# Attention and feed-forward layer on one core: divided segment chains joined in pairs, another table of projection steps for the first batch, and 20 more exponential blocks on VectorE

## The edit

Three things. First, the second half of a segment's chain is done once for two segments: each segment's division and subtraction stay, the even one writes rows 0 to 63 and the odd one rows 64 to 127, and squares, sums, power, scaling, transpose and the wait for the store come once per pair, over 128 rows. The scaling is one instruction in place of two, four smaller stores follow a pair, and a batch's last pair is finished in the first segment of the next batch. Second, in the bodies of the first batch the 8 "a" steps lie in segments 0 to 6 by the table A_FIRST in place of segments 0 to 3, with the splitting and the stores moved with them and the normalization in segment 7 in place of 3. Third, `shared(k)` allows blocks in the first segment of later batches and one in segments 3, 5 and 7 of each turn, and counts a step of the first batch as lighter: 170 blocks in place of 150.

```diff
+    A_FIRST = [(2, 3, 4, 6, 8, 10, 12, 13), (0, 1, 2, 4, 6, 8, 10, 12)]
...
-        return (3 * NB + 14 if body < GP - 1 else BODY - 4)
+        return (BODY - 8 if body < GP - 1 else BODY - 4)
...
-            put("a", body + NC, A_TURN if turn else [part(i + (body == 0)) for i in range(A_STEPS)])
+            put("a", body + NC, A_TURN if turn else [part(p) for p in (range(A_STEPS) if b else A_FIRST[body > 0])])
...
-    S_LINKS, E_LINKS, P_LINKS = 6, 2, 4
+    S_LINKS, S_BOTH, E_LINKS, P_LINKS = 4, 2, 2, 4
+    SEG_PAIRS = ALL_SEGS // 2
...
-        if k % (GP * SEGS) == 0 or k == ALL_SEGS - 1 or (turn and seg >= 3):
+        if k in (0, ALL_SEGS - 1):
             return 0
+        if turn and seg >= 3:
+            return {3: 1, 5: 1, 7: 1}.get(seg, 0)
...
-        return 2 if sum(light.get(step, 4) for step in steps) <= 2 and not normed else 1
+        return 2 if sum(light.get(step, 4 if b else 2) for step in steps) <= 2 and not normed else 1
...
+            def attention_store(body, segments):
+                sp.wait_ge(seg_done, body * SEGS + segments[-1] + 1)
+                for at in segments:
+                    group, tc = group_of(body, at), place_of(body, at)[1]
+                    for h in range(2):
+                        rows, row = slice((group * 2 + h) * VD, (group * 2 + h + 1) * VD), (at % 2) * 64 + h * 32
+                        sp.dma_start(attn_scr[body // GP:body // GP + 1, rows, tc * CH:(tc + 1) * CH].rearrange("o d (q t) -> q (o d) t", q=2),
+                                     seg_o[row:row + 32, :]).then_inc(seg_stored, DMA)
...
+                    if b > 0 and gp == 0:
+                        e_modulation(b - 1)
+                        attention_store(body - 1, (SEGS - 2, SEGS - 1))
+                        sp.wait_ge(seg_stored, b * (GP * SEGS * 2 * DMA))
...
-                if b < B - 1:
-                    sp.wait_ge(seg_stored, (b + 1) * (GP * SEGS * DMA))
...
-                    pool.wait_ge(seg_ms_done, body * SEGS + s + 1)
-                    nc.gpsimd.tensor_tensor(seg_rs[:, :], seg_ms[:, :], neg_half[0:64, :], ALU.pow).then_inc(seg_rs_done, 1)
+                    k = body * SEGS + s
+                    if k % 2 and k < ALL_SEGS - 1 or k == ALL_SEGS - 2:
+                        rows = slice(0, P if k % 2 else 64)
+                        pool.wait_ge(seg_ms_done, k // 2 + 1)
+                        nc.gpsimd.tensor_tensor(seg_rs[rows, :], seg_ms[rows, :], neg_half[rows, :], ALU.pow).then_inc(seg_rs_done, 1)
...
+                k = body * SEGS + s
+                rows, many = (slice(0, P), 2) if k % 2 else (slice(0, 64), 1)
+                dve.wait_ge(seg_rs_done, k // 2 + 1)
+
+                V.tensor_tensor(seg_n[rows, :, :, :].rearrange("p m q d -> p q m d"), seg_d[rows, :, :].rearrange("p (q m) d -> p q m d", q=2),
+                                seg_rs[rows, :].rearrange("p (q m o) -> p q m o", q=2, o=1).broadcast_to([rows.stop, 2, NQ // 2, VD]), ALU.mult).then_inc(s_chain_n, 1)
+                dve.wait_ge(s_chain_n, k // 2 + 1)
+
+                dve.wait_ge(seg_stored, k // 2 * (4 * DMA))
+                V.transpose(seg_o[rows, :], seg_n[rows, :, :, :].rearrange("p m q d -> p (m q d)")).then_inc(seg_done, many)
...
-                        if u % NB == 5 and seg % (GP * SEGS) > 0:
+                        if u % NB == 5 and seg > 0:
 
                             for j in range(shared(seg)):
                                 share_read(seg, j)
-                            segment_norms((seg - 1) // SEGS, (seg - 1) % SEGS)
+                            if seg % 2 == 0 or seg == ALL_SEGS - 1:
+                                segment_norms((seg - 1) // SEGS, (seg - 1) % SEGS)
```

More of the change, by code:

```diff
@@ L105, in adaln_diff_attention @@
     LAST = B * GP - 1
+    ALL_SEGS = B * GP * SEGS
     def close(first):
@@ L165, in steps_of @@
         return at
-    S_LINKS, E_LINKS, P_LINKS = 6, 2, 4
+    S_LINKS, S_BOTH, E_LINKS, P_LINKS = 4, 2, 2, 4
+    SEG_PAIRS = ALL_SEGS // 2
     D_UNIT, D_BEHIND, D_SECOND, D_LINKS = 6, 14, (10, 13), 5
-    ALL_SEGS = B * GP * SEGS
     def shared(k):
@@ L245, in adaln_diff_attention, with splits @@
     Q = CH // 2
-    SPLITS = {1: (0,), 2: (1, 2), 3: (3,)}
+    def splits(body, s):
+        if body < GP - 1:
+            first = 1 if body else 2
+            return (s - first,) if first <= s < first + 4 else ()
+        return {1: (0,), 2: (1, 2), 3: (3,)}.get(s, ())
     M_LINKS = 2 + 4 + M_BOUNDS + 1 + P_LINKS
@@ L312, in adaln_diff_attention @@
         seg_w = sb("seg_w", [P, CH // 32, VD])
[L313 to L318, removed]
+        seg_w2 = sb("seg_w2", [P, CH // 32, VD])
+        seg_d = sb("seg_d", [P, CH // 32, VD])
+        seg_sq = sb("seg_sq", [P, CH // 32, VD])
+        seg_ss = sb("seg_ss", [P, CH // 32])
+        seg_ms = sb("seg_ms", [P, CH // 32])
+        seg_rs = sb("seg_rs", [P, CH // 32])
+        seg_n = sb("seg_n", [P, CH // 64, 2, VD])
+        seg_o = sb("seg_o", [P, CH // 2])
         seg_a = sb("seg_a", [32, CH // 32, 2 * VD])
-        seg_o = sb("seg_o", [32, CH])
         d_y = sb("d_y", [P, 2 * CH])
@@ L690, in _ @@
                             sp.dma_start(subln_sb[h * VD:(h + 1) * VD, :], subln.rearrange("(d o) -> d o", o=1)).then_inc(subln_loaded, DMA)
+                    if b > 0 and gp == 0:
+                        e_modulation(b - 1)
+                        attention_store(body - 1, (SEGS - 2, SEGS - 1))
+                        sp.wait_ge(seg_stored, b * (GP * SEGS * 2 * DMA))
                     if 0 < b < B - 1:
-                        if gp == 0:
-                            e_modulation(b - 1)
                         e_loads(b - 1, gp)
                     elif b == B - 1 and gp < 2:
-                        if gp == 0:
-                            e_modulation(b - 1)
                         e_loads(b - 1, 2 * gp)
@@ L705, in _ @@
                         if b < B - 1:
-                            for i in SPLITS.get(s, ()):
+                            for i in splits(body, s):
                                 a_store_qk(body + NC, b + 1, gp, i)
-                            if s == 4:
+                            if s == (7 if body < GP - 1 else 4):
                                 a_store_v(body + NC, b + 1, gp)
@@ L726, in _ @@
                             tc = (body - LATE) * 2 + s // 4 - 1
-                            sp.wait_ge(seg_stored, (body * SEGS + s) * DMA)
+                            sp.wait_ge(seg_stored, (body * SEGS + s) * 2 * DMA)
                             e_loads(b, tc)
@@ L741, in _ @@
                             group_maxima(b, gp * 2 + 3, 1)
-                        sp.wait_ge(seg_done, body * SEGS + s + 1)
-                        if body * SEGS + s == ALL_SEGS - 1:
+                        k = body * SEGS + s
+                        if k == ALL_SEGS - 1:
+                            sp.wait_ge(seg_done, k + 1)
                             break
-                        group, tc = group_of(body, s), place_of(body, s)[1]
-                        sp.dma_start(attn_scr[bass.ds(b, 1), bass.ds(group * 32, 32), tc * CH:(tc + 1) * CH].rearrange("o p t -> p (o t)"),
-                                     seg_o[:, :]).then_inc(seg_stored, DMA)
+                        if k == ALL_SEGS - 2:
+                            attention_store(body, (s,))
+                        elif k % 2 and (k + 1) % (GP * SEGS):
+                            attention_store(body, (s - 1, s))
                         if s == NC:
@@ L860, in _ @@
                     if b < B - 1:
-                        if s in SPLITS and shared(body * SEGS + s):
+                        if splits(body, s) and shared(body * SEGS + s):
                             pool.wait_ge(d_done, SHARES[body * SEGS + s + 1])
-                        for i in SPLITS.get(s, ()):
+                        for i in splits(body, s):
                             a_split_parts(body + NC, i)
@@ L877, in _ @@
                             nc.gpsimd.memset(tile.rearrange("p s t -> p (s t)").bitcast(F32), ONE_PAIR).then_inc(late_cleared, 1)
-                    if body * SEGS + s == ALL_SEGS - 1:
-                        break
-                    pool.wait_ge(seg_ms_done, body * SEGS + s + 1)
-                    nc.gpsimd.tensor_tensor(seg_rs[:, :], seg_ms[:, :], neg_half[0:64, :], ALU.pow).then_inc(seg_rs_done, 1)
+                    k = body * SEGS + s
[3 more added lines that the diff above has]
+                        nc.gpsimd.tensor_tensor(seg_rs[rows, :], seg_ms[rows, :], neg_half[rows, :], ALU.pow).then_inc(seg_rs_done, 1)
             for h in range(2):
-                pool.wait_ge(seg_ms_done, ALL_SEGS + h)
+                pool.wait_ge(seg_ms_done, SEG_PAIRS + 1 + h)
                 c = slice(h * (Q // 32), (h + 1) * (Q // 32))
-                nc.gpsimd.tensor_tensor(seg_rs[:, c], seg_ms[:, c], neg_half[0:64, c], ALU.pow).then_inc(seg_rs_done, 1)
```

(41 more changed lines are left out.)

## What the kernel has to compute

```python
h = _layernorm(x) * (1 + ca) + sa
q, k, v = h @ Wq.T * 8 ** -0.5, h @ Wk.T, h @ Wv.T     # q, k: 32 heads of 8; v: 16 heads of 16
aw = softmax(q @ k.T).reshape(B, 16, 2, T, T)
attn = (aw[:, :, 0] - lam * aw[:, :, 1]) @ v           # lam: one scalar
attn = attn * rsqrt(mean(attn * attn, -1) + 1e-5) * subln_w * (1.0 - LAMBDA_INIT)
x = x + ga * (attn @ Wo.T)
h = _layernorm(x) * (1 + cb) + sb
x = x + gb * (h @ (ternary(Wf) * scale).T)
```

## The kernel as it stood

| what | before |
|---|---|
| runs, median (lowest to highest) | 3743.6 us (3743.2 to 3746.02) |
| the profiled execution: own time, span of its trace | 3744.85 us, 3743.1 us |
| busy TensorE; ScalarE; VectorE; GpSimd | 3626.1 us (97%); 3677.4 us (98%); 2315.4 us (62%); 624.2 us (17%) |
| chain that ended last: ScalarE; TensorE; issue | 53%; 32%; 13% |
| transpose of a segment's sums (L1545), first and last start | 124.7 us, 3700.6 us |
| granted TensorE clock, mean | 0.997 |

### One profiled run, no edit

How to read it: one execution, slowest core, us unless ns; L and a number is a source line. 1 busy time by engine, 2 the same in 40 slices (tenths; PEclk the granted TensorE clock), 3 DMA queues, 4 the chain that set the end, 5 groups by cost and what they waited for, 6 DMA issues and landing times.

```text
span 3743.1 us, 76471 instructions
## 1 busy us (share of the span) xinstructions
PE 3626.1 (97%) x32302; PEld 925.2 (25%) x32302; DVE 2315.4 (62%) x3629; ACT 3677.4 (98%) x4038; POOL 624.2 (17%) x404
## 2 busy tenths in 40 slices
PE   7999999999999999999999999999999999999999
PEld 5222222122222222222222222222222222212223
DVE  7477686772266666566335675666533666677665
ACT  4999999999999999999999999999999999999998
POOL 5111202112121211212112121121211111111111
PEclk9999999999999999999999999999999999999999
DMA  8211121112112222112221212213113220110000
GB/s 263 61 46 36 44 50 42 37 41 62 40 45 49 53 61 44 48 41 60 51 54 48 54 47 52 52 48 64 37 42 79 58 45 15 38 32 15 20 20 25
DMA packets 133775, 189.29 MB, mean 51 GB/s; under 512 B 11456, under 2 KB 108528, under 8 KB 133416
## 3 DMA queue, kind: packets, MB, share of 16 engines
q1 hardware_dynamic: 132600, 183.44, 20.0%
q10 hardware_dynamic: 816, 0.79, 0.1%
HBM read 98.59 MB, written 85.40 MB: 49 GB/s over the span
## 4 chain that ended last, share of the span: by engine, by line
ACT 53%; PE 32%; issue 13%; SPq 1%; DVE 1%; DMA 0%; POOL 0%; DVEq 0%; POOLq 0%; ACTq 0%
ACT probs L971 52%; PE ps L1110 17%; PE ps L1074 10%; PE ps L1003 2%; ACT wmod_sb L971 2%; PE ps L1011 1%; PE ps L997 1%; DVE seg_t L1545 1%; SPq L532 0%; PE ps L1096 0%; PE ps L1045 0%; DMA wmod_sb<-in_wmod_dram 0%; PE ps L1068 0%; SPq L582 0%; PE ps L1032 0%
## 5 line engine op out<-in xcount | busy, mean ns | idle before, releaser
L971 ACT ACTIVATE probs<-ps 128x1024 f32<-128x1024 f32 x3880 | 3573.8, 1151 | 8.5 <-PE ps L1074 6.9
L1110 PE MATMUL ps<-probs,values 128*32 128x512 f32 x14552 | 1931.4, 605 | 7.0 <-DVE seg_t L1545 3.9
L1074 PE MATMUL ps<-queries,keys 51*128 51x512 bf16 x7680 | 1266.0, 384 | 79.7 <-ACT probs L971 23.9
L881 POOL TENSOR_TENSOR seg_rs<-seg_ms,neg_half 64x16 f32<-64x16 f32 x127 | 367.6, 2894 | 2395.4 <-DVE seg_ms L1554 2395.4
L1074 PEld LDWEIGHTS ps<-queries,keys 51*128 51x128 bf16 x7680 | 311.5, 93 | 1525.0 <-ACT probs L971 1341.4
L1545 DVE STREAM_TRANSPOSE seg_t<-ps 128x512 f32<-128x512 f32 x127 | 91.0, 717 | 659.3 <-PE ps L1110 659.3
L1110 PEld LDWEIGHTS ps<-probs,values 128*32 128x32 f32 x14552 | 290.1, 108 | 595.9 <-issue 487.2
L1461 DVE TENSOR_SCALAR d_y<-ps 128x1024 f32<-128x1024 f32 x108 | 132.2, 1224 | 153.1 <-PE ps L1074 153.1
L1481 DVE SCALAR_TENSOR_TENSOR wmod_sb<-wmod_sb,gates 128x1024 f32<-128x1024 f32 x150 | 183.8, 1225 | 5.2
L1480 DVE SCALAR_TENSOR_TENSOR wmod_sb<-wmod_sb,d_y 128x1024 f32<-128x1024 f32 x150 | 183.7, 1225 | 5.1
L1479 DVE SCALAR_TENSOR_TENSOR wmod_sb<-wmod_sb 128x1024 f32<-128x1024 f32 x150 | 183.5, 1224 | 4.4
(11 more groups left out here) (194 smaller groups left out, 2024.1 us busy)
## 6 DMA issues: line engine op xcount, KB each, us to landing
queries<-q_scr SPq DMA_DIRECT2D x58, 384.0 KB
keys<-k_scr SPq DMA_DIRECT2D x58, 384.0 KB
v_scr<-a_v SPq DMA_DIRECT2D x16, 1024.0 KB, 4.5
values<-v_scr SPq DMA_DIRECT2D x29, 512.0 KB
k_scr<-a_parts SPq DMA_DIRECT2D x28, 384.0 KB, 2.6
q_scr<-a_parts SPq DMA_DIRECT2D x28, 384.0 KB, 2.6
e_x<-in_x_dram SPq DMA_DIRECT2D x18, 512.0 KB, 6.0
attn_scr<-seg_o SPq DMA_DIRECT2D x127, 64.0 KB, 1.7
```

The lines of the kernel that those rows point to most:

```text
L881: nc.gpsimd.tensor_tensor(seg_rs[:, :], seg_ms[:, :], neg_half[0:64, :], ALU.pow).then_inc(seg_rs_done, 1)
L971: nc.scalar.activation(exps_of(body * (2 * BODY) + n), slots[slot_of(body, n)], ACT.Exp).then_inc(exp_done, 1)
L1074: last = nc.tensor.matmul(slots[slot_of(body, n)][:, half, :], keys[buf][at:at + KS_ROWS, n % PAIRS, blk * P:(blk + 1) * P], queries[buf][ ...
L1110: last = nc.tensor.matmul(pv[j:j + VW, :], values[buf][:, blks[pair], half, :], probs_of(unit, pair)[:, half, :], start=(blk == sums[0]), ...
```

## On the chip

About level: a run takes 0.15% less time than it did.

| what | before | after |
|---|---|---|
| median of 20 runs each (lowest to highest) | 3744.01 us (3742.78 to 3748.17) | 3739.03 us (3736.14 to 3744.13) |
| ratio after to before | | 0.9985, 95% interval 0.9979 to 0.9991 |
| the profiled execution: own time, span | 3744.85, 3743.1 us | 3739.59, 3737.9 us |
| busy TensorE, ScalarE, VectorE, GpSimd | 3626.1, 3677.4, 2315.4, 624.2 us | 3617.1, 3665.2, 2292.9, 441.5 us |
| exponentials on ScalarE (two groups of rows) | 3880 + 66 | 3856 + 70 |

The kernel is 5 us faster, 0.15%, where 21.5 us were forecast. Its page shows the work moved as planned: 20 exponentials fewer on ScalarE, and VectorE less busy in spite of 20 blocks more, because the chains by pairs took 282 instructions from it.

What follows compares the result with a forecast made beforehand. ScalarE and TensorE were taken to limit in turns where the change acts. Savings of 13, 7 and 3.5 us sum to 23.5 us, less 2 us for new waits: 3722 us forecast, range 3712 to 3733 us.

Steps and rivals of the forecast that it cites:

- the first batch: Bodies 0 to 2: steps spread out and 5 blocks more save 4 to 4.5 us a body, about 13 us.
- the gain from spreading: First batch: crowded segments take 28.5 us, empty ones with two blocks 27.1 us; spread out, most should take about 27.4 us.
- What a block is worth: ScalarE, 0.905 us an exponential, asks 28.1 us for a segment with one block shared and 27.15 us with two.
- The turns: Four segments of a turn took 116.7 us with ScalarE full; nine blocks moved, at about 0.75 us each, give 7 us.
- First segments of later batches: Batches 1 to 3: two blocks, mostly capped by TensorE, save about 1.2 us each segment, 3.5 us.
- the gated weights: First segment of a batch: they precede the second block; 1 us waits in 25 segments would give about 3746 us.
- New waits: Waits at no stated place, for which 2 us were taken off the sum of 23.5 us.
- The shorter chains: Remaining segments of later batches: TensorE at its limit, so VectorE's shorter chain gives nothing and only makes room.

## Review

### Why the prediction was wrong, and where the gain went

**Main cause.** The kernel became 5.0 us faster where 21.5 us were forecast, because 13 us of the forecast were to come from the first batch, and that part brought 1.2 us: segments 1 to 23 took 644.4 us before and 643.2 us after, and 644.4 us again with the first batch alone put back. The reason given was that two projection steps crowd TensorE in segments 0 to 3 of a body (28.5 us each), that segments without steps take 27.1 us, and that spread steps and five more blocks (exponentials handed to VectorE) would bring most segments to 27.4 us. All three lengths were off. The four crowded segments of the second body took 28.10, 28.46, 28.49 and 28.20 us; only the middle two had been read. The window of 108.5 us read as four empty segments was cut by eye and ended 2.1 us short; the transposes enclose them in 110.8 us, 27.7 us each. And the spread segments take 27.86 us. Even the three lengths as stated give 4 x 1.1 - 4 x 0.3 = 3.2 us a body, 9.6 us for three, and not the 4 to 4.5 us a body that made the 13. The step that failed in the mechanism is the gain from spreading: with one block, a segment with two steps took 28.45 us (first batch put back) and one with a single step 28.5 us (at most one block in bodies 0 to 2), so there the second step cost nothing that spreading could give back. Of the rest of the account between the two traces, the last body of each batch (the turns) gave 5.9 us of the 7 forecast, the first segments of later batches took 2.5 us and the start of body 14 took 2.3 us, and 2.5 us lie ahead of the attention.

**What a block is worth.** In the first batch the prediction took a segment with one block at 28.1 us and one with two at 27.15 us, the whole 0.905 us between two exponentials for the second block. That holds only where ScalarE has no gaps. A segment with two blocks and a step lasts 27.86 us, 30 x 0.905 = 27.15 us plus 0.71 us of gaps; with one block 28.5 us, 28.06 plus 0.44 us. The second block thus brings 0.27 us of gaps and is worth 0.64 us there. Taking 19 second blocks away again agreed: 12.5 us more in the trace's segments, 0.66 us a block, and 11 to 12 us in the medians. Why the gaps grow is argued and not shown: a score slot (PSUM that the next scores need) read by VectorE is held 1.22 us, longer than an exponential's 0.905 us, and in the stretch of the changed kernel around one pair of blocks TensorE's weight load waits 0.8 us for it. The row of the waits there (who waited for whom: us in total, times, longest), with that for the slots of ScalarE:

```profile
PEld ps L1098 <- ACT probs L995: 4.5, 6, 1.0
PEld ps L1098 <- DVE wmod_sb L1485: 0.8, 1, 0.8
```

Waits of the same length stand there for ScalarE's slots, so the row does not single the hold out. The five extra blocks (the block that segment 7 lost to the normalization already taken off) should give 3.2 us. Part of the rest went back through steps added to segments that had none (27.68 to 27.86 us) and through the first segments of the second and third body, which have the same steps and blocks as before and went from 28.10 to 28.26 and 28.61 us.

**The turns.** Forecast 7 us for nine blocks at 0.75 us; measured 5.9 us, 2.1, 1.9 and 2.0 us in the three turns. Right in kind and nearly in size, though not evenly: in the first turn, segments that had no block went from 29.33 to 28.50 us with one, while segment 3 of a turn gained only 0.31 us.

**First segments of later batches.** Forecast a gain of 3.5 us for six blocks; in the changed kernel's trace they took 2.5 us more than before. The prediction looked at the gated weights and dismissed them, rightly for these segments: VectorE does not wait for them here. It missed a gap in front. At a batch start VectorE loads a flag, tests it and jumps over code that is not needed, and has 3.3 us without work there. The gap stood in the kernel before as well, behind the last segment's chain and with no block to read:

```profile
1011.60 0.81 DVE L1403 TENSOR_SCALAR a_hT<-ps,cols_sb 128x512 f32<-128x512 f32 x1 [2.88 <-issue]
```

Now it lies right ahead of two blocks. VectorE reads the first one 7.5 us after the transpose in place of 5.7 us in an ordinary segment, and TensorE stands still for the slot. The waits within the first segment of batch 2 of the changed kernel:

```profile
DVE a_hT L1427 <- issue: 3.4, 1, 3.4
PE ps L1098 <- DVE d_y L1485: 1.7, 1, 1.7
```

With flag, test and jump taken out of VectorE's program the segments of batches 1 and 2 fell from 29.40 and 30.35 to 28.25 and 27.79 us. With their blocks taken out instead, the three segments together were 2.5 us shorter than in the changed kernel. Between the other traces the loss is smaller: where TensorE's clock did not fall, the three took 88.6 and 89.5 us with the blocks and 88.3 us without.

The Trainium skill's page "Advanced Engine Details and Errata" (Control Flow Timing) gives about 108 ns for a compare and branch. By that the test and jump by themselves are not what takes 3.3 us; whether the load of the flag or the jump over the code takes it, no row and no run here separates.

**Batch 3 has a further delay.** One pass of VectorE from SBUF to SBUF, 0.69 us elsewhere, took 2.41 us while GpSimd filled two tiles (3.38 us with VectorE's branch removed, where it lay under more of the fills), and ended half a microsecond after the second in both. VectorE's read of the second block came 10.5 us after the transpose with the branch and without, and a segment of 29.98 us was seen both with the branch (at most one block in bodies 0 to 2) and without it. A pass that read PSUM beside the first fill kept its 1.22 us. The fills were there before the change, with no block beside them; no run moved them. The Trainium skill's "GPSIMD Engine Reference" (Specifications) says that GpSimd shares its interfaces to SBUF with VectorE, with contention for VectorE's instructions in a 2-port mode or with two inputs from SBUF. The trace agrees that the two contend; in which mode the pass ran no row shows.

**New waits.** The prediction took 2 us off for waits it did not place; there was a loss of 2.3 us at the start of body 14, and that the sizes are close is luck. Four small stores for a pair take 2.43 us of issue where one store took 0.32 us, the loads of the gate rows stand behind them, VectorE waits 2.6 us, the second block is late, and TensorE waits 1.75 us for it. The prediction had named this mechanism for batch starts and held the earlier issue of those loads against it, which is true of batches but not of body 14. Loads moved ahead of the stores: segment 112 back from 30.23 to 27.68 us, 3737.2 us in all. Over the six traces with the loads behind the stores, segments 112 and 113 together cost 0.5 to 4.2 us more than before; what spreads them is the clock.

**The clock.** The prediction had no term for TensorE's clock. In the kernel before, the granted clock was full throughout the attention (120 to 3690 us). In the changed kernel's trace it fell three times to 0.50, the lower level (1.2 GHz of 2.4), for about 3.4 us each: in the first segments of batches 2 and 3 and around the end of segment 112. Each fall came right after TensorE had stood idle 1.65 to 1.75 us for a late block. Below are three stretches inside the falls, with window, us, busy (x count) of PE, PEld, VectorE, ScalarE and GpSimd, granted clock, DMA share and GB/s, and then the row of TensorE with the idle time ahead of the first of them:

```profile
1916.00:1919.00 3.00, 3.00 (x16) 0.40 (x14) 2.88 (x5) 1.94 (x2) 0.00 (x0) 0.50 0.02 5
2831.00:2834.00 3.00, 3.00 (x14) 0.33 (x12) 2.96 (x4) 2.10 (x3) 0.00 (x0) 0.50 0.06 16
3302.00:3305.00 3.00, 3.00 (x16) 0.33 (x12) 1.45 (x3) 1.14 (x3) 0.00 (x0) 0.50 0.00 0
```

```profile
1915.76 1.40 PE L1098 MATMUL ps<-queries,keys 51*128 51x512 bf16 x6 [1.65 <-DVE d_y L1485]
```

The first of these places in the kernel with at most one block in bodies 0 to 2, whose code there is the same: nearly the same idle time, and no fall.

```profile
1929.27 0.82 PE L1098 MATMUL ps<-queries,keys 51*128 51x512 bf16 x6 [1.56 <-DVE d_y L1485]
```

```profile
1930.00:1933.00 3.00, 2.83 (x30) 0.69 (x28) 2.91 (x4) 3.00 (x4) 0.00 (x0) 1.00 0.02 5
```

Waits of 1.74 and 1.79 us also passed without a fall in other edits, so what decides between the two stays open. The price can be read by comparing traces with and without a fall: 30.35 us against 29.19 to 29.42 us in batch 2, 31.02 us against 29.98 to 30.52 us in batch 3, 57.6 us against 55.9 to 56.2 us for segments 112 and 113. By these the three falls cost the changed kernel's trace some 3 to 4 us, an estimate. With the gate rows loaded ahead of the stores there was no late block in segment 112 and no fall there; no run was made to vary the idle time alone.

**The shorter chains.** Forecast as worth nothing in themselves, and so it was: alone they gave a ratio of 1.0003 (0.9993 to 1.0013). The reason given, TensorE at its limit (56.75 of 57.0 us busy), is not borne out: two segments of the first batch with half as many steps and the same one block also took 57.0 us.

**Open.** 2.5 us of the difference between the two traces lies ahead of the attention's first exponential (90.37 us before, 87.86 us after), where the change does next to nothing. Segment 0 ends 34.3 us later in both, at 124.7 and 122.2 us. Over the traces of the edited kernels this end lies between 122.0 and 124.7 us: at 124.7 us with the first batch put back, at 122.0 us with the pair chains alone, which have the same prologue and segment 0. So at least part of it is scatter between executions; how much of the measured 5.0 us is owed to it stays open.

### What to carry to other kernels

Cut stretches at an event that ends each stage, never by eye: the window cut by eye made a segment 0.6 us too short, as much as the gain expected for each (13 us over 23 segments). Then redo the sum from the lengths that it names. Where an engine's rows overlap, its busy share hides its gaps, so compare the stage's length with count times start distance, once for each mix of work, before pricing a moved piece of work. And when work moves to a helper engine at a seam of the program, look at what that engine does there that never mattered: a branch, a wait for loads, another engine's fills. Look at TensorE's granted clock behind each new wait, too: the wait can cost more than its own length.

### What the runs showed of the hardware that was not expected

TensorE's granted clock fell from 1.00 to 0.50 for about 3.4 us after idle times of 1.65 to 1.75 us in the middle of full work, and did not fall after others of 1.56 to 1.79 us. VectorE had 3.3 us without work, put down to "issue", where it loads a flag, tests it and jumps over code, and 0.30 us with all three taken out. A rounding pass over 128x1024 words took 0.69 us alone and up to 3.38 us beside GpSimd's fills. SyncE's queue took 2.43 us to issue four stores of 32 KB, where one store of 64 KB had taken 0.32 us.
